# The last node stage moved inside the product stage of a graph network, and edge scalars given transposed

## The edit

The function `last_nodes` is gone. Its work on the nodes is done by `product_edges` itself: in rounds 3 to 49 of eight groups the engines also process one step of 256 nodes, each piece of it behind a fixed group of the round (`slot`), for nodes whose sums are complete by then. The nodes left over (steps 47 and 48, of 256 and 212 rows) are processed after the last group; if the first node of the groups shows that a step would have come too early, all 49 steps are done after the last group instead. Separately, the edge scalars come from numpy already transposed for each group, so that TensorE's four transposes and ScalarE's copy of a group are gone.

```diff
+PAIR = 2
+NP = -(-NB // PAIR)
+LAGGING = 3
+ROUNDS = NG // SLOTS
+INNER = ROUNDS - LAGGING
...
+def split_rounds(engine, body):
+    for s in range(SLOTS):
+        body(s, s, 0, None)
+    with engine.Fori(1, LAGGING) as r:
+        for s in range(SLOTS):
+            body(r * SLOTS + s, s, r, None)
+    for s in range(SLOTS):
+        body(LAGGING * SLOTS + s, s, LAGGING, 0)
+    with engine.Fori(LAGGING + 1, ROUNDS) as r:
+        for s in range(SLOTS):
+            body(r * SLOTS + s, s, r, r - LAGGING)
+    for g in range(ROUNDS * SLOTS, NG):
+        body(g, g % SLOTS, ROUNDS, None)
...
-        scal = sb("scal", [P, SLOTS, T * ES])
+        scal = sb("scal", [P, SLOTS, T // 2 * P])
         rows = sb("rows", [P, SLOTS, T, D])
-        scal_t = sb("scal_t", [P, T // 2 * P])
...
+        agg = sb("agg", [P, 2, PAIR, P])
+        x1 = sb("x1", [P, PAIR, D])
+        skip = sb("skip", [P, PAIR, D])
+        mix = sb("mix", [P, PAIR, D])
+        y = sb("y", [P, PAIR, D])
+        out = sb("out", [P, PAIR, D])
+        conv = sb("conv", [P, PAIR, W])
...
+        def node_rows(dram, i, blocks):
+            if blocks[-1] == P:
+                return [(slice(0, P), slice(0, PAIR),
+                         dram[bass.ds(i * (PAIR * P), PAIR * P), :].rearrange("(s p) d -> p s d", p=P))]
+            return [(slice(0, n), slice(j, j + 1),
+                     dram[(i * PAIR + j) * P:(i * PAIR + j) * P + n, :].rearrange("(s p) d -> p s d", s=1))
+                    for j, n in enumerate(blocks)]
+        FULL = [P] * PAIR
+        def last_steps(engine, label, body):
+            start, nth = [engine.alloc_register(f"t_{label}_{n}") for n in ("start", "nth")]
+            engine.wait_ge(early, 3)
+            engine.load(start, c.first_step[0:1, 0:1])
+            engine.reg_mov(nth, INNER)
+            with engine.Fori(start, NP - 1) as i:
+                body(engine.snap(i, min_val=0, max_val=NP - 2),
+                     engine.snap(nth, min_val=INNER, max_val=INNER + NP - 2), FULL)
+                engine.reg_add(nth, nth, 1)
+            body(NP - 1, engine.snap(nth, min_val=INNER + 1, max_val=INNER + NP - 1), REST)
+            return nth
...
+                def load_nodes(i, n, blocks):
+                    if later(n, 1):
+                        sp.wait_ge(mixed, n * MIXED)
+                    for dst, src in ((x1, x1_dram), (skip, skip_dram)):
+                        parts = node_rows(src, i, blocks)
+                        for p, sl, rows_ in parts:
+                            sp.dma_start(dst[p, sl], rows_).then_inc(nodes_landed, 16 * PAIR // len(parts))
+                def body(g, slot, r, i):
                     at = g * GE if not isinstance(g, int) else min(g * GE, E - GE)
                     if later(g, SLOTS):
                         past = worked_out(sp, past_reg, g - (SLOTS - 1))
                         landed = worked_out(sp, landed_reg, r * (16 * T))
-                        sp.wait_ge(turned_ready, past)
-                    sp.dma_start(scal[:, slot], scalars[bass.ds(at, GE), :].rearrange("(p t) e -> p (t e)", t=T)
+                        sp.wait_ge(layer1_ready, past)
+                    sp.dma_start(scal[:, slot], scalars[bass.ds(g, 1)].rearrange("a p e -> p (a e)")
                                  ).then_inc(loaded[slot], 16)
                     if later(g, SLOTS):
...
+                    if i is not None and slot == 6:
+                        load_nodes(i, i, FULL)
+                split_rounds(sp, body)
+                nth = last_steps(sp, "sp", load_nodes)
+                sp.reg_mul(nth, nth, 32)
+                sp.reg_add(nth, nth, 32)
+                sp.wait_ge(out_stored, 32 * NP)
+                sp.wait_ge(out_stored, nth)
...
-                def turn(g):
-                    act.wait_ge(turned_ready, g + 1)
-                    if later(g, 1):
-                        act.wait_ge(layer1_ready, g)
-                    act.activation(scal_t[:], turned[:], ACT.Copy).then_inc(scal_t_ready, 1)
...
+                def keep(n, blocks):
+                    act.wait_ge(bank_ready, n + 1)
+                    if later(n, 1):
+                        act.wait_ge(y_ready, n)
+                    for j, k in enumerate(blocks):
+                        last = act.activation(conv[0:k, j], in_bank[0:k, j], ACT.Copy)
+                    last.then_inc(conv_ready, 1)
+                def take_sines(n):
+                    act.wait_ge(args_ready, n + 1)
+                    act.activation(trig[:], args[:], ACT.Sin).then_inc(trig_ready, 1)
+                def take_roots(n):
+                    act.wait_ge(var_ready, n + 1)
+                    act.activation(root[:], mean_var[:, :, 1], ACT.Sqrt, bias=eps[:, 0:1]).then_inc(root_ready, 1)
+                def normalise(i, n, blocks):
+                    act.wait_ge(shift_ready, n + 1)
+                    if later(n, 1):
+                        act.wait_ge(out_stored, n * 32)
+                    for j, k in enumerate(blocks):
+                        last = act.activation(out[0:k, j], y[0:k, j], ACT.Identity, bias=shift[0:k, j:j + 1],
+                                              scale=rstd[0:k, j:j + 1])
+                    last.then_inc(out_ready, 1)
+                    act.wait_ge(out_ready, n + 1)
+                    parts = node_rows(out_dram, i, blocks)
+                    for p, sl, rows_ in parts:
+                        act.dma_start(rows_, out[p, sl]).then_inc(out_stored, 32 // len(parts))
+                def step(i, n, blocks):
+                    keep(n, blocks)
+                    take_sines(n)
+                    take_roots(n)
+                    normalise(i, n, blocks)
                 hide(0)
-                turn(1)
                 scale_ad(0, 0, 0)
                 hide(1)
-                def body(g, slot, r):
-                    if not isinstance(g, int) or g + 2 < NG:
-                        turn(g + 2)
+                def body(g, slot, r, i):
                     if not isinstance(g, int) or g + 1 < NG:
                         scale_ad(g + 1, (slot + 1) % SLOTS, r + (slot + 1) // SLOTS)
                     if not isinstance(g, int) or g + 2 < NG:
                         hide(g + 2)
-                split_groups(act, body)
+                    if i is not None and slot == 1:
+                        keep(i, FULL)
+                    if i is not None and slot == 3:
+                        take_sines(i)
+                    if i is not None and slot == 5:
+                        take_roots(i)
+                    if i is not None and slot == 7:
+                        normalise(i, i, FULL)
+                split_rounds(act, body)
+                last_steps(act, "act", step)
...
-                def turn(g, slot, r):
+                def layer_1(g, slot, r):
                     pe.wait_ge(loaded[slot], r * 48 + 48)
                     if later(g, 1):
                         pe.wait_ge(hidden_ready, g)
-                    for j in range(T // 2):
-                        mm = pe.transpose(turned[:, j * P:(j + 1) * P], scal[:, slot, j * P:(j + 1) * P],
-                                          c.ident[:])
-                    mm.then_inc(turned_ready, 1)
-                def layer_1(g):
-                    pe.wait_ge(scal_t_ready, g + 1)
-                    pe.matmul(layer1[:], c.w_fc1[:], scal_t[:], start=True, stop=True).then_inc(layer1_ready, 1)
+                    pe.matmul(layer1[:], c.w_fc1[:], scal[:, slot], start=True, stop=True
+                              ).then_inc(layer1_ready, 1)
...
+                def convolve(i, n, blocks):
+                    pe.wait_ge(agg_ready, n + 1)
+                    for j, k in enumerate(blocks):
+                        pe.matmul(in_bank[0:k, j], agg[:, 0, j, 0:k], c.w_ad[:], start=True, stop=False)
+                        mm = pe.matmul(in_bank[0:k, j], agg[:, 1, j, 0:k], c.w_bc[:], start=False, stop=True)
+                    mm.then_inc(bank_ready, 1)
+                def convolve_alone(i, n, blocks):
+                    pe.wait_ge(hidden_ready, NG)
+                    pe.wait_ge(conv_ready, n)
+                    convolve(i, n, blocks)
+                layer_1(0, 0, 0)
                 layer_2(0, 0)
-                layer_1(1)
-                def body(g, slot, r):
+                layer_1(1, 1, 0)
+                def body(g, slot, r, i):
                     first, past = bounds.of(slot)
-                    if not isinstance(g, int) or g + 2 < NG:
-                        turn(g + 2, (slot + 2) % SLOTS, r + (slot + 2) // SLOTS)
                     if not isinstance(g, int) or g + 1 < NG:
                         layer_2(g + 1, (slot + 1) % 2)
                     bounds.load_next(g, slot)
+                    if i is not None and slot == 2:
+                        pe.wait_ge(conv_ready, i + 1)
                     if not isinstance(g, int) or g + 2 < NG:
-                        layer_1(g + 2)
```

(151 more changed lines are left out.)

154 lines of the change are left out of this document (removed).

## The computation

```
x  = layernorm(x + gcn2(gcn1(x)))                     # called x1 in the kernel
f0, f1 = x0 @ W_l1_0, x1 @ W_l1_1                     # node table, gathered by src
h  = 1.679 * silu(edge_scalars @ (W_fc1 / 8))         # 412500 x 64
wA, wC, wD, wB = split(h @ (W_fc2 / 8), 4)            # 412500 x 128
outA = wA * g0 * e0;  outB = wB * einsum(g1, e1) / sqrt(3)
outC = wC * g0 * e1;  outD = wD * g1 * e0
mA..mD = segment_sum(out, edge_dst) / 4               # per node
c0 = mA @ W_l2_A0 + mB @ W_l2_B0;  c1 = mC @ W_l2_C1 + mD @ W_l2_D1
angle = 0.1 * (mA @ W_l3_A + mB @ W_l3_B) * s         # s = node_vec1 / 8
out = layernorm(x + cos(angle) * skip + sin(angle) * (c0, c1) * s)
```

## Baseline

| | whole span | product stage, 5000 to 6000 us | 7880 to 7920 us | 7920 to 7960 us |
|---|---|---|---|---|
| TensorE matmul busy | 6958.6 us | 843.59 us | 1.41 us | 0.00 us |
| VectorE busy | 4767.8 us | 608.34 us | 34.44 us | 35.20 us |
| ScalarE busy | 3998.6 us | 284.67 us | 15.60 us | 20.46 us |
| GpSimd busy | 3371.1 us | 755.88 us | 24.29 us | 25.32 us |
| granted TensorE clock | | 0.82 | 0.55 | 0.50 |

### Its profile

The page is one execution under the profiler, slowest core; times in us unless marked ns, Lnnn a source line. Parts: engine busy times, 40 slices in busy tenths (PEclk is TensorE's granted clock), DMA queues, the critical chain, the costliest instruction groups (busy, mean ns, idle before and its releaser), DMA issues. The chain is left out here.

```text
span 7983.8 us, 127285 instructions
## 1 busy us (share of the span) xinstructions
PE 6958.6 (87%) x39386; PEld 5756.5 (72%) x39387; DVE 4767.8 (60%) x8504; ACT 3998.6 (50%) x7572; POOL 3371.1 (42%) x3516
## 2 busy tenths in 40 slices
PE   6999996999996999997888888888888888888884
PEld 4666664888885888886777777777777777777774
DVE  9999996333334333335666666666666666666666
ACT  6999995666664666665222222222222222222224
POOL 2111110000001000002777777777777777777773
PEclk9999998999998999998788888888888888888886
DMA  4666666555554555555333333333333333333323
GB/s 90 141 141 138 135 138 165 145 145 146 146 145 132 145 145 146 146 146 166 85 81 81 81 81 81 81 81 81 81 81 81 81 81 81 81 81 81 81 74 104
DMA packets 623442, 884.05 MB, mean 111 GB/s; under 512 B 197342, under 2 KB 511165, under 8 KB 616913
## 3 DMA queue, kind: packets, MB, share of 16 engines
q1 hardware_dynamic: 496126, 496.93, 22.1%
q0 software_dynamic: 114320, 377.25, 20.0%
q10 hardware_dynamic: 12738, 6.40, 0.3%
HBM read 684.41 MB, written 195.81 MB: 110 GB/s over the span
## 5 line engine op out<-in xcount | busy, mean ns | idle before, releaser
L1479 POOL DMA_INDIRECT t_rows<-table,t_ends x3224 | 3042.3, 944 | 1009.0 <-issue 964.6
L915 ACT ACTIVATE c_wide_act<-c_raw 128x1024 fp32r<-128x1024 uint8 (+1 forms) x1400 | 1458.0, 1044 | 648.3 <-PE c_sums L989 641.2
L970 DVE CAST c_wide_dve<-c_raw 128x1024 fp32r<-128x1024 uint8 (+1 forms) x1400 | 771.0, 552 | 1353.7 <-PE c_sums L989 1353.7
L1578 PEld LDWEIGHTS t_sums<-t_hot,t_msg_ad 128*128 128x128 f32 x6464 | 915.9, 224 | 913.2 <-issue 912.4
L989 PE MATMUL c_sums<-c_wide_act,c_parts 128*128 128x512 f32 (+1 forms) x5600 | 1485.9, 387 | 70.0 <-DVE c_parts L954 65.4
L1578 PE MATMUL t_sums<-t_hot,t_msg_ad 128*128 x6464 | 953.9, 311 | 622.3 <-DVE t_hot L1666 622.1
L1491 ACT ACTIVATE t_scal_t<-t_turned 128x512 f32<-128x512 f32 x403 | 240.6, 597 | 2204.2 <-PE t_turned L1539 2199.2
L989 PEld LDWEIGHTS c_sums<-c_wide_act,c_parts 128*128 128x128 f32 x5600 | 1045.4, 189 | 290.3 <-issue 79.9
L1633 DVE TENSOR_TENSOR t_ge<-t_rows,t_edge 128x768 f32<-128x768 f32 x403 | 384.7, 955 | 1424.5 <-DMA t_rows<-table,t_ends 1416.6
L989 PE MATMUL c_sums<-c_wide_dve,c_parts 128*128 128x512 f32 (+1 forms) x4200 | 1169.1, 387 | 0.0
L683 ACT ACTIVATE a_a_sb<-a_sums 128x784 bf16<-128x784 f32 x1568 | 1141.0, 943 | 24.2 <-PE a_sums L650 23.8
(11 more groups left out here) (198 smaller groups left out, 6021.2 us busy)
## 6 DMA issues: line engine op xcount, KB each, us to landing
c_raw<-a_dram SPq DMA_DIRECT2D x672, 448.0 KB, 3.4
a_dram<-a_a_sb POOLq DMA_DIRECT2D x49, 3136.0 KB, 18.2
t_scal<-in_edge_attr SPq DMA_DIRECT2D x403, 256.0 KB
t_rows<-table,t_ends POOLq DMA_INDIRECT x3224
t_ends<-in_edges SPq DMA_DIRECT2D x403, 8.0 KB
t_attrs<-in_edge_attr SPq DMA_DIRECT2D x403, 16.0 KB
c_raw<-a_dram SPq DMA_DIRECT2D x28, 224.0 KB, 2.5
table<-n_out SPq DMA_DIRECT2D x24, 256.0 KB, 2.3
```

The lines of the kernel that those rows point to most:

```text
L915: act.activation(to, of, ACT.Copy).then_inc(act_wide, 1)
L970: dve.tensor_copy(to, of).then_inc(dve_wide, 1)
L1479: pool.indirect_dma_start(out=rows[:, slot, t, :], out_offset=None, in_=table, in_offset=bass.IndirectOffsetOnAxis(ap=ends[:, slot, t:t + ...
L1578: pe.matmul(sums[:, of, 0:WIDE], msg_ad[:, slot % 2, t, :], hot[:, of, t, :], start=t == 0, stop=t == T - 1)
```

## On the chip

Change in run time: -1.5%.

| | before | after |
|---|---|---|
| median of the timed runs | 7985.4 us (7982.94 to 7988.28) | 7861.93 us (7861.74 to 7866.29) |
| span of the profiled execution | 7983.8 us | 7859.9 us |
| last gather starts / last sums are added | 7810.69 / 7833.27 us | 7815.33 / 7837.95 us |
| left from the end of the last sums | 150.2 us | 21.7 us |

The ratio is 0.9848, with a 95% interval of 0.9836 to 0.986: the kernel is 1.5% faster. The predicted time was 7868 us.

A forecast was written before the change was run, and what follows sets the result against it. GpSimd's gathers were taken to bound the product stage, with idle engine time absorbing the moved node work. 7984.2 less the 150 us last stage plus 34 us of left-over steps gave 7868 us, 8 in 10 between 7856 and 7886.

The forecast's parts named there:

- the last node stage: End of the kernel, 7833.6 to 7983.8 us: its 150 us go, and two left-over steps take its place.
- The gathers bound the product stage: Product stage: one GpSimd gather every 1.247 us sets the pace, eight making a group of 9.98 us.
- slack only: Product stage: taking the transposes from TensorE and their 0.6 us copy from ScalarE shortens no group, only widens slack.
- The slack took the moved work: Product stage: about 28 us of idle VectorE per eight-group round absorbs a node step's some 10 us.
- a piece that makes VectorE wait until the gathers run out of slots: Product stage: 4 us in each of 47 rounds adds 188 us, giving 8056 us; slower by over 0.2% had chance 0.04.
- The left-over steps: After the last sums: two serial steps of 16 us each, no overlap to speak of, 34 us with the last store.
- the two table loads: Within each left-over step: sine with its table 1.6 us and root with its table 1.6 us, counted in the chain.
- mixing and statistics: Within each left-over step: 3.4 us, with four VectorE passes at 478 ns each.
- the normalising: Within each left-over step: two passes of 482 ns, counted in the serial chain.
- the angles: Within each left-over step: 2.3 us of the estimated 16 us.
- The last sums: End of the product stage: the last sums are still added at 7833.3 us.
- keep their pace to the end: Product stage: gathers are not slowed by the moved work; the last still starts near 7810.7 us.

The follow-up runs named there:

- the two runs with added operations: Changed kernel plus, behind every group, one VectorE 128x512 copy of the sums (7874.36 us), or a maximum of the sums with themselves (7920.88 us).
- another run: Changed kernel plus, behind every group, a VectorE maximum of the 128x512 sums with themselves: 7920.88 us.

## Afterwards

### Why the prediction was right

**The main cause.** The kernel is 123.5 us faster because the last node stage no longer stands behind the product stage. From the end of the last sums to the end of the program it took 150.2 us and now takes 21.7; 4.7 us of that come back, since the last sums come later. With the transposes and their copy put back and the node steps kept inside, the kernel took 7861.3 us, as with both changes (7861.9).

**The gathers bound the product stage.** This was read from 802 gathers in 1000 us with a constant 0.30 us between them, and from VectorE's wait of 3.58 us a group for rows. It held: with seven gathers of eight a group the time fell by 504 us, 403 times one gather. With six it no longer fell in proportion (6981 us where 6857 would follow), and the trace has VectorE and ScalarE waiting for TensorE's second layer. So the gathers are the bound of a group from 10 us down to 8.7 at least, and no longer at 7.8.

**The transposes gave nothing.** Forecast as slack only, and so it was: alone they moved the time from 7985.1 to 7984.9 us. Even TensorE's busy time did not fall (843.6 to 853.7 us in 1000), since its granted clock went from 0.82 to 0.76. The engine did less and was granted less.

**The slack took the moved work.** The way in which the forecast could have failed, a piece that makes VectorE wait until the gathers run out of slots, did not come up even when forced: with all pieces of a step behind one group VectorE took no messages for some 12 us, and the kernel took 7861.5 us.

**The left-over steps were mis-sized.** The prediction put them at 34 us: two steps of 16 us, one after the other with no overlap to speak of, and a store. They took 21.7 us, with 8.83 from the first step's start to the second's. Of the 7.2 us too much in a step, 2.7 are the two table loads, added to a chain that they run beside. 1.2 are mixing and statistics, 2.2 us for 3.4: the four VectorE passes were taken at 478 ns, the mean of a stage in which GpSimd was computing too, and took 0.30 us each. 1.0 is the normalising, which runs beside the next step's copy. The rest is spread over the angles (1.8 us for 2.3), the copies, the products and the hops. Three left-over steps instead of two cost 10.9 us, 47 more in the loop 9.37 us each.

**The last sums did not stay where they were.** They were forecast at 7833.3 us and came 4.7 us later. The first gather was 1.5 us earlier (3785.5 for 3787.0 us, within the spread of executions), but the row of gathers took 4029.8 us instead of 4023.7. The prediction had the gathers keep their pace to the end, and that step failed by 6 us: idle VectorE time is not free where GpSimd gathers beside it. 50 gathers of 3224 were held up, most of them by a VectorE operation that was under way as they began. With the copy of the sums moved to ScalarE the row took 4024.3 us.

**How close it came is partly luck.** The two errors, 12.3 us too much and 4.7 us too little, are of opposite sign and leave 7.6 us. Another 1.6 us come off because the stretches are of profiled executions and were taken from a timed median (the profiled span lies 0.4 us below the median used before the change, 2.0 us below the one after). That leaves the 6 us by which 7868 missed 7861.9. With the left-over steps sized right and the gathers' loss still unseen the sum would have been 7855.7 us, just under the stated range.

**What is left.** A step moved into the last three groups gave another 9 us, 7852.9 us, the best kernel here that the runs tell apart. The end still holds 13.9 us of TensorE at half its clock for the last group's sums.

### What to carry to other kernels

Ask of a serial stage at the end whether its work is ready piece by piece while another stage waits for something else; here all 49 steps cost 150 us behind the stage, and 47 of them 6 us inside it. Before adding relief to an engine, look at who waits for it: 403 groups with four transposes less changed nothing, because VectorE's idle time ended with the rows and not with TensorE. When pricing a serial chain by rows of another stage, take out what runs beside it (table loads behind a bracket that names another engine) and use durations of the same form.

### What the runs showed of the hardware

- A GpSimd gather of 944 ns can be held by a VectorE copy between SBUF tiles or by a VectorE operation with two SBUF inputs. If the operation has begun before the gather (by 0.04 us or more in all 349 cases of the two runs with added operations) and is still running some 0.15 us into it, the gather ends 0.81 us after the operation does: 1.03 us long where a copy ended 0.22 us into it, 1.11 at 0.30, 1.18 at 0.36 or 0.37, the same 1.11 beside a maximum that ended at 0.29 or 0.30, and 1.43 beside one that ended at 0.62. A copy can also hold the gather's end, which then comes 0.11 us after its own (copies that end 0.87, 0.90 and 0.94 us into the gather: 0.98, 1.01 and 1.05 us); the maxima never did.
- Where the gather came first, it was the operation that could take longer: a copy that began 0.52 to 0.66 us into a gather ended 1.19 to 1.20 us after the gather's start, up to 0.68 us long instead of 0.43. Copies that began 0.15 to 0.41 us into one took their 0.43 us and held nothing.
- The message operations, of which all but the reduction (one SBUF input) have one operand in PSUM, meet as many gathers and lengthen none: before the change none of the 3224 took over 0.97 us.
- The Trainium skill says in "SBUF — State Buffer", section "SBUF: two separate sides", that VectorE and GpSimd share a pair of ports, that a VectorE operation in a two-port mode or with two SBUF inputs (the latter only against a GpSimd operation that reads SBUF) or a GpSimd operation takes it for the whole instruction, and that the one that starts first blocks the other. The traces agree for the operation that began first: the gather goes on only when it has ended. They differ for the gather, which shuts a copy out in part of its 944 ns only. That it is the ports was not measured by itself.
- How many operations meet a gather in a way that costs depends on where they fall in its 1.25 us beat: 77 of 403 copies held one, and of the longer maxima 318.
- TensorE's granted clock moved against relief, at the same rate of groups: 0.82 with the transposes and 0.76 without before the node steps moved, 0.81 and 0.77 with them inside. From 7810 us to the end of the kernel after it is 0.50, and 16 products take 3.67 us where they take 1.99 in a stretch of another run with a clock of 1.00.
